# Attention with a mixture-of-experts side path on eight cores: queries loaded two superblocks ahead, four chunks cast straight to SBUF, a rotation in three operations, projections in two parts

### What does this kernel compute?

```python
# x: [8, 4096, 1024]; 16 heads of 64
def attn(x):
    Q, K, V = x @ Wq + bq, x @ Wk + bk, x @ Wv + bv
    Q, K = rope(Q), rope(K)
    # rope: even, odd columns over the whole width of 1024, then
    #   concat([even*cos - odd*sin, even*sin - odd*cos])
    Q, K, V = split into 16 heads
    S = where(causal, -inf, Q @ K^T)
    return (softmax(S / 8) @ V) @ Wo + bo

x = layernorm(x + attn(x))
# 2048 tokens (those of sequence 0) go through 8 experts, top 2:
ffn(x) = sum over chosen e of w_e * (swiglu(x @ gate_up[e] + b) @ down[e] + bd)
x = layernorm(x + ffn(x))
```

### Which lines change?

Four things change, and one goes with them. The queries of a superblock s are loaded at the start of s - 2 instead of s - 1 (those with the fourth buffer excepted). Chunks 2 and 3 of the input are cast straight into XT when its former chunk has been used, and all copies through DRAM are made after that. The rotation of a K or Q unit takes two products with a broadcast operand and one difference, instead of two products and two differences. Units K, Q, B and O are issued in two parts of eight matmuls in different slots, each with half the weight in the spreading of units over slots; between the parts a unit keeps its bank, and a row-maximum unit may come between. With these, the normalised side rows (H1) are cast by VectorE, transposed by TensorE (two new units T) and copied by ScalarE, instead of going through DRAM with eight transposing transfers.

```diff
-    PARTS = {"K": 1, "Q": 1, "Q2": 1, "V": 1, "B": 1, "O": 1, "G": 1, "D": 1, "S1": 1, "M": 1}
+    PARTS = {"K": 2, "Q": 2, "Q2": 1, "V": 1, "B": 2, "O": 2, "G": 1, "D": 1, "T": 1, "S1": 1, "M": 1}
...
-                        items.append((share, 8 if x.kind in ("K", "Q", "O", "B") else 4, (x, p, parts)))
+                        items.append((share, 1 if x.kind == "T" else 4, (x, p, parts)))
                         if p < parts - 1 and short and short[0][0] < share + (0.15 if s > 3 else 0.0):
                             items.append((share, 1, (short.pop(0)[1], 0, 1)))
...
-                longs += [(0.25, Unit("O", 3, 0)), (0.3, Unit("O", 3, 1))]
+                longs += [(0.25, Unit("O", 3, 0)), (0.3, Unit("O", 3, 1)), (0.6, Unit("T", 0)), (0.62, Unit("T", 1))]
...
     def pe_x(e, n):
-        if n < 2:
+        if n < 4:
             e.wait_ge(s_xs[n], 16)
         else:
-            e.wait_ge(s_xt[n % 2], 16 * (n // 2))
+            e.wait_ge(s_xt[n % 2], 16 * (n // 2 - 1))
...
+        if x.kind == "T":
+
+            e.wait_ge(s_hb, x.a + 1)
+            for k in range(8):
+                i = e.matmul(aux[:, 128 * k:128 * (k + 1)], H1[:, 1024 * x.a + 128 * k:1024 * x.a + 128 * (k + 1)],
+                             IDENT[:, :], start=True, stop=True)
+            i.then_inc(s_u, 1)
+            return
...
-            e.wait_ge(s_rope, 4 * r)
-        t2 = T[:, 0:2 * nq]
-        e.tensor_tensor(t2, EO[:, 0:2 * nq], tab[:, 0:2 * nq], ALU.mult).then_inc(s_rope, 1)
-        e.wait_ge(s_rope, 4 * r + 1)
-        e.tensor_tensor(st[:, 0:nq], t2[:, 0:nq], t2[:, nq:2 * nq], ALU.subtract).then_inc(s_rope, 1)
-        e.wait_ge(s_rope, 4 * r + 2)
-        e.tensor_tensor(t2, EO[:, 0:2 * nq], tab[:, nq:3 * nq], ALU.mult).then_inc(s_rope, 1)
-        e.wait_ge(s_rope, 4 * r + 3)
-        e.tensor_tensor(st[:, nq:2 * nq], t2[:, 0:nq], t2[:, nq:2 * nq], ALU.subtract).then_inc(s_rope, 1)
+            e.wait_ge(s_rope, 3 * r)
+        even, odd = (EO[:, nq * i:nq * (i + 1)].unsqueeze(1).to_broadcast([128, 2, nq]) for i in range(2))
+        st2, t2 = (a[:, 0:2 * nq].rearrange("p (a c) -> p a c", a=2) for a in (st, T))
+        tab2 = [tab[:, nq * i:nq * (i + 2)].rearrange("p (a c) -> p a c", a=2) for i in range(2)]
+        e.tensor_tensor(st2, even, tab2[0], ALU.mult).then_inc(s_rope, 1)
+        e.tensor_tensor(t2, odd, tab2[1], ALU.mult).then_inc(s_rope, 1)
+        e.wait_ge(s_rope, 3 * r + 2)
+        e.tensor_tensor(st2, st2, t2, ALU.subtract).then_inc(s_rope, 1)
...
         e.dma_start(XT[1][:, :], io["x0T"][1]).then_inc(s_xs[1], 16)
-        xcast(2)
         e.dma_start(WQ[0][:, :], io["wq"][0]).then_inc(s_wq[0], 16)
         e.dma_start(XQ, io["xqT"]).then_inc(s_xq, 16)
-        xcast(3)
+        for n in range(2, 4):
+            e.wait_ge(s_u, od.find[("V", n - 2, 1, 0, 0)].u + 1)
+            e.dma_start(XT[n - 2][:, :], io["x0T"][n]).then_inc(s_xs[n], 16)
         pool_weights(e, 1)
-        xcast(0)
-        xcast(1)
+        for i in range(4):
+            xcast(i)
         e.dma_start(FW[:, :], io["wo"]).then_inc(s_wo, 16)
...
             if qbuf(s) == 3:
                 at(od.begin[s - 7] + 1, "q", s)
             else:
-                at(od.begin[s - 1] + 1, "q", s)
+                at(od.begin[s - 2] + 1, "q", s)
```

More of the change, by code:

```diff
@@ L279, in build_program @@
     ctxs_d = dram("ctxs_d", [8, 128, 256], BF16)
-    h1_d = dram("h1_d", [NQ2, D], BF16)
     def sb(name, shape, dt):
@@ L328, in build_program @@
     XQ, H1T = HB[:, 0:2048], HB[:, 0:2048]
+    H1 = HB[:, 2048:4096]
     BVB, INTT, CXS = HB[:, 2048:3072], HB[:, 2048:4096], HB[:, 2048:4096]
@@ L354, in build_program @@
     s_wo = sem("wo_ld")
-    s_xs = [sem(f"xt_first{i}") for i in range(2)]
+    s_xs = [sem(f"xt_first{i}") for i in range(4)]
     s_xt = [sem(f"xt{i}") for i in range(2)]
@@ L366, in build_program @@
     s_fw = [sem(f"fw{i}") for i in range(4)]
-    s_h1d, s_h1t = sem("h1_st"), sem("h1_t")
+    s_hb, s_h1t = sem("h1_bf"), sem("h1_t")
     s_dnb = [sem(f"dnb{i}") for i in range(2)]
@@ L420, in pe_bank @@
             e.wait_ge(s_row, y.i + 1)
+        elif y.kind == "T":
+            e.wait_ge(s_h1t, y.i + 1)
         else:
@@ L489, in pe_waits @@
             e.wait_ge(s_fw[pc % 4], 16 * (pc // 4 + 1))
-            e.wait_ge(s_h1t, 128)
+            e.wait_ge(s_h1t, 2)
         else:
@@ L618, in build_program @@
     ffn_slot = last_d.slot + LAG
+    side_o = od.find[("O", 3, 1, 0, 0)]
     def dve_max(e, x):
@@ L820, in vector_program @@
                 dve_scale(e, x)
+            if k == side_o.slot + 5:
+                e.wait_ge(s_u, side_o.u + 1)
+                for u in range(2):
+                    e.wait_ge(s_on, u + 1)
+                    e.tensor_copy(H1[:, 1024 * u:1024 * (u + 1)],
+                                  ACC[:, 1024 * u:1024 * (u + 1)]).then_inc(s_hb, 1)
             if k == ffn_slot:
@@ L846, in act_unit @@
             if x.rope > 0:
-                e.wait_ge(s_rope, 4 * x.rope - 1)
+                e.wait_ge(s_rope, 3 * x.rope - 1)
             for half in range(2):
@@ L850, in act_unit @@
                              bias=BKQ[:, col + half:col + half + 1]).then_inc(s_eo, 1)
+        elif x.kind == "T":
+            e.wait_ge(s_u, x.u + 1)
+            e.activation(H1T.rearrange("p (k c) -> p k c", k=8)[:, :, 128 * x.a:128 * (x.a + 1)],
+                         aux[:, :].rearrange("p (k c) -> p k c", k=8), AF.Copy).then_inc(s_h1t, 1)
         elif x.kind == "V":
@@ L1054, in pool_program @@
                 else:
[L1055 to L1059, removed]
+                    e.wait_ge(s_hb, 2)
                     e.wait_ge(s_cf, 5)
@@ L1079, in sp_x @@
         pos = n % 4 if n < 16 else 7 - (n - 16) % 8
-        if n >= 2:
+        if n >= 4:
             e.wait_ge(s_xc[ci], 16)
@@ L1085, in sp_x @@
             y = od.find[("K", n - 2, 0, 0, 0)] if n - 2 < 16 else od.find[("Q", n - 2, 0, 0, 0)]
-            e.wait_ge(s_rope, 4 * y.rope + 3)
+            e.wait_ge(s_rope, 3 * y.rope + 2)
         e.dma_start(TAB[n % 2][:, :], io["tab"][g, pos]).then_inc(s_tab[n % 2], 16)
@@ L1093, in sp_rope @@
             n = x.a
-            e.wait_ge(s_rope, 4 * r + 4)
+            e.wait_ge(s_rope, 3 * r + 3)
             if n >= NSLOT:
@@ L1182, in sync_program @@
         side = od.find[("O", 3, 1, 0, 0)].slot
-        at(side + 7, "h1t", 0)
         for ex in range(NE):
@@ L1197, in sync_program @@
                 elif what == "tabq":
-                    e.wait_ge(s_rope, 4 * od.find[("Q2", x - 1, 0, 0, 0)].rope + 3)
+                    e.wait_ge(s_rope, 3 * od.find[("Q2", x - 1, 0, 0, 0)].rope + 2)
                     e.dma_start(TABQ[:, :], io["tabq"][x]).then_inc(s_tabq, 16)
@@ L1230, in sync_program @@
                     e.dma_start(out_d[r:r + 128, :], XN[o % 3][:, :]).then_inc(s_os[o % 3], 16)
[L1231 to L1237, removed]
                 elif what == "dnb":
```

### What did one profiled run look like?

How to read it: one execution, slowest core, us unless ns; L and a number is a source line. 1 busy time by engine, 2 the same in 40 slices (tenths; PEclk the granted TensorE clock), 3 DMA queues, 4 the chain that set the end, 5 groups by cost and what they waited for, 6 DMA issues and landing times.

```text
span 3666.0 us, 62638 instructions; the slowest of 8 cores (3625.9 to 3666.0 us)
## 1 busy us (share of the span) xinstructions
PE 2757.1 (75%) x14384; PEld 1296.3 (35%) x14384; DVE 1990.2 (54%) x2511; ACT 1773.8 (48%) x3677; POOL 237.1 (6%) x209
## 2 busy tenths in 40 slices
PE   3466667885888887888888777888887798877764
PEld 1234434332333343343333433433333333333321
DVE  4222246654766655666656546666665576554443
ACT  0122322353555554555555545655555576555543
POOL 0000000044000000000000000000000001001111
PEclk8788889898999998999999989999999999988877
DMA  9555422313222223222222312222222001111223
GB/s 151 115 118 126 99 80 91 99 45 78 53 38 52 57 72 71 47 62 47 39 57 51 76 45 57 61 47 39 57 51 59 24 24 37 53 58 63 77 87 108
DMA packets 105148, 244.65 MB, mean 67 GB/s; under 512 B 16100, under 2 KB 66180, under 8 KB 98052
## 3 DMA queue, kind: packets, MB, share of 16 engines
q0 software_dynamic: 18864, 82.85, 14.4%
q1 hardware_dynamic: 85972, 157.81, 13.4%
HBM read 273.64 MB, written 48.91 MB: 88 GB/s over the span
## 4 chain that ended last, share of the span: by engine, by line
PE 56%; DVE 17%; issue 11%; DMA 6%; ACT 5%; POOL 2%; SPq 1%; DVEq 1%; another core or an unknown queue 0%; ACTq 0%; POOLq 0%
PE AUX L447 12%; PE CTX L582 11%; PE S L563 10%; DVE MX L626 9%; PE AUX L516 8%; PE AUX L521 4%; PE AUX L534 3%; PE AUX L529 3%; ACT P L885 2%; DMA QP<-q_d 2%; PE AUX L540 2%; DVE CXB L686 2%; DMA XT<-xbf_d 1%; POOL XN L1069 1%; DVE XN L757 1%
## 5 line engine op out<-in xcount | busy, mean ns | idle before, releaser
L626 DVE TENSOR_REDUCE MX<-AUX 128x2 f32<-128x1024 f32 (+2 forms) x1200 | 1338.6, 1137 | 573.9 <-PE AUX L447 400.7
L885 ACT ACTIVATE P<-S 128x512 bf16<-128x512 f32 (+9 forms) x2560 | 1256.3, 534 | 654.8 <-PE S L563 380.5
L582 PE MATMUL CTX<-P,VP 128*128 128x512 bf16 (+9 forms) x2560 | 927.0, 364 | 374.1 <-ACT P L885 228.7
L447 PE MATMUL AUX<-KP,QP 128*128 128x512 bf16 (+2 forms) x2400 | 734.6, 381 | 335.1 <-DVE MX L626 128.4
L563 PE MATMUL S<-QP,KP 128*128 128x512 bf16 (+9 forms) x2560 | 928.0, 365 | 4.9 <-ACT P L885 0.7
L582 PEld LDWEIGHTS CTX<-P,VP 128*128 128x128 bf16 x2560 | 255.6, 100 | 747.8 <-issue 575.9
L447 PEld LDWEIGHTS AUX<-KP,QP 128*128 128x128 bf16 x2400 | 189.7, 99 | 723.1 <-issue 685.6
L563 PEld LDWEIGHTS S<-QP,KP 128*128 128x128 bf16 x2560 | 254.2, 99 | 289.2 <-issue 73.6
L849 ACT ACTIVATE EO<-AUX,BKQ 128x512 bf16<-128x512 f32 (+1 forms) x168 | 104.5, 673 | 439.6 <-PE AUX L516 430.0
L671 DVE TENSOR_TENSOR T<-EO,TAB 128x1024 bf16<-128x1024 bf16 x80 | 55.3, 691 | 436.9 <-ACT EO L849 436.6
L516 PE MATMUL AUX<-XT,WK 128*128 128x512 bf16 x768 | 199.7, 420 | 90.2 <-DMA XT<-xbf_d 55.2
(11 more groups left out here) (90 smaller groups left out, 1846.8 us busy)
## 6 DMA issues: line engine op xcount, KB each, us to landing
XT<-xbf_d SPq DMA_DIRECT2D x46, 1024.0 KB, 5.7
FW<-gu POOLq DMA_DIRECT2D x64, 512.0 KB, 5.2
TAB<-tab SPq DMA_DIRECT2D x48, 384.0 KB, 6.6
FW<-dn POOLq DMA_DIRECT2D x32, 512.0 KB, 5.1
XN<-x SPq DMA_DIRECT2D x32, 512.0 KB, 4.1
out<-XN SPq DMA_DIRECT2D x32, 512.0 KB, 2.9
KP<-ST SPq DMA_DIRECT2D x192, 64.0 KB, 2.0
QP<-q_d SPq DMA_DIRECT2D x32, 260.0 KB
```

The costliest lines, as they stand in the source:

```text
L447: i = e.matmul(aux[:, 512 * hh:512 * hh + cols], qp[:, qbuf(s), h, 128 * qt:128 * (qt + 1)], kp[:, n % NSLOT, h, 0:cols], start=True, stop ...
L582: e.matmul(CTX[:, c0:nq], vp[:, n % NSLOT, kt % 4, VO[h]:VO[h] + 128], P[t % 3][:, c0:nq], start=first, stop=last).then_inc(s_pv, 1)
L626: e.tensor_reduce(mx[:, m, 2 * p:2 * p + 2, qt, c], aux[:, :].rearrange("p (b n) -> p b n", b=2)[:, :, 0:cols], axis=AX.X, op=ALU.max).the ...
L885: e.activation(P[t % 3][:, c0:nq], S2[t % 3][:, c0:nq], AF.Exp, scale=0.125).then_inc(s_exp, 1)
```

### How long did it take before?

| what | value |
|---|---|
| time, median of 3 runs | 3663.51 us (3659.69 to 3808.41) |
| profiled execution, its time | 3667.69 us |
| its span on the slowest core (core 4) | 3666.0 us |
| TensorE matmuls busy | 2757.1 us, 75% |
| VectorE busy | 1990.2 us, 54% |
| ScalarE busy | 1773.8 us, 48% |
| GpSimd busy | 237.1 us, 6% |
| mean granted TensorE clock, core 4 | 0.914 |
| DMA engines' busy share in the first two fortieths of the span | 9 and 5 tenths |

### What did the forecast say?

TensorE was taken to set the pace over most of the span, busy 75% with mixed waits; 33, 26 and 25 us, and nothing for rotation and transposes, summed to 84 us, giving 3580 us, range 3525 to 3645 us.

### Did it help?

Run time went down by 2.7%.

The changed kernel takes 3565.69 us (median; 3556.06 to 3570.34), against 3664.43 us before. The ratio is 0.9731, with a 95% interval of 0.9704 to 0.9758: 99 us, or 2.7%, faster.

A forecast was written before the change was run, and what follows sets the result against it.

The forecast's parts named there:

- the 33 us forecast for the head: Before the first attention step: casting the fourth K projection's input chunk straight into its buffer saves 33 us.
- the transposes: Side rows transposed through TensorE: they replace a transfer that costs little, so the gain is nothing.
- That is worth 33 us: In the head: the fourth chunk landing at about 80 us instead of about 115.4 us shortens the time by 33 us.
- The queries, forecast at 26 us: After 560 us: loading one superblock earlier removes all but the longest of 47.8 us of TensorE's waits, 26 us net.
- The single wait of 19.7 us: TensorE's longest wait for queries after 560 us: put to a load the change leaves alone, so expected to stay.
- The projections in two parts, forecast at 25 us: About a hundred 16-matmul projections, split, give back some 0.25 us each of TensorE's waits for exponentials: 25 us.
- The way to the other side that I had priced at 120 us: Split projections leave row-maximum matmuls one buffer: 1.2 us exposed beside some hundred, 3700 us; slower by over 2%: chance 0.06.
- The rotation, forecast at nothing: On VectorE: 80 rotations at about three times 692 ns save 13 us of its work, and nothing in time.
- VectorE, which is not the limit there: At the rotations: VectorE does not set the pace, so its 13 us saved bring nothing.

### Why was the prediction right, and where it was not?

The time fell where the forecast put it, 3566 against 3580 us, and the sum came out near (99 against 84 us). The terms did not, so that the sum came near is in part luck: the 33 us forecast for the head were not there, and 30 us for the rotation were there that were forecast at nothing.

The main cause: three of the five edits carry the gain, each about a third. With the projections issued in one part again the kernel took 40.8 us more, with the queries loaded late again 31.2 us more, and with the rotation in four operations 30 us more. The direct casts and the transposes carry nothing that shows: a kernel without them and without the short rotation stood at 0.9836 of the time before, one with them and without the short rotation at 0.9823, with intervals that overlap.

The head, the time up to the first attention step, was forecast at 33 us for the direct casts (from 115.4 us to an estimated 80 us, which is 35) and gave nothing. The fourth chunk did land early, at 56 us instead of 115 us, but the first attention step began at 167.9 us instead of 167.0 us. The step that failed is "That is worth 33 us": I took the wait that ended last for the only one. Behind the chunk the rotated keys and queries still go out through DMA engines that the bulk casts keep full (their busy share is 0.88 to 1.05 between 60 and 146 us); a store of keys took 48.1 us and those of the queries 25.2 us, and TensorE waited 67.5 us for queries, where it had waited 55.2 us for the two later chunks and 16.6 us for queries. With the bulk casts held back, and the load of the fifth chunk with them, the stores landed in 2.6 and 1.9 us (medians) and the first step came 63.1 us earlier, which shows the cause; 43.4 us of that came back as waits of the superblock that follows. The Trainium skill, on its page "DMA: Bandwidth & Descriptors", section "Issuing engines are not separate DMA queues", says that transfers from different issuing engines run on the same 16 DMA engines and interleave; SyncE's small stores beside GpSimd's casts agree, at 12.6 against 2.6 us for 64 KB.

The queries, forecast at 26 us (47.8 us of waits less one of 19.7 us, which is 28, taken as 26 net): right in size, 31.2 us, wrong in place. The single wait of 19.7 us, which I put to a load that the change leaves alone, was one that it moves, and it vanished. It gave almost nothing, since TensorE then waited for the experts' first weights as long as it had waited for both: 26.4 us, against 12.5 + 13.5 us with the queries late. GpSimd issues those weights behind its own sums, 161.0 us after the start of superblock 4 with early queries and 161.9 us with late ones, so they do not come sooner with the queries. The gain came from the stages behind (a superblock is one round of four heads; there are 36): 16.4 us in superblocks 6 to 27 and 18.0 us in 28 to 35.

The projections in two parts, forecast at 25 us through fewer waits for exponentials: 40.8 us. The step of the prediction holds in kind, since that wait fell by 29.8 us in superblocks 6 to 27, from 112 times to 72. The way to the other side that I had priced at 120 us, row maxima that wait because a split projection holds its accumulator bank, was there too: TensorE's waits for row maxima rose by 18.1 us there and those for ScalarE to empty a bank by about 19 us, which is more than the split had saved. So TensorE's idle time did not shrink; its busy time fell, by 47.4 us for the same matmuls. In superblocks 6 to 27, where it fell by 20.9 us, the clock is not the reason: the mean record of a matmul lasts 328.5 and 327.6 ns at mean clocks of 0.971 and 0.973. The matmuls stand closer together: 757 pauses between records instead of 810, and 1358 instead of 1591 starts over 230 ns after the one before. In superblocks 0 to 3 both changed: 213 pauses instead of 269, and a mean clock of 0.89 instead of 0.87.

The rotation, forecast at nothing, was worth 30 us. The step that failed is "VectorE, which is not the limit there". VectorE is busy 55% of the changed kernel's span, and 62% in superblocks 6 to 27 (1151.57 of 1861.3 us), yet TensorE's largest waits in that stage are for VectorE's row maxima (107.8 us) and context copies (96.9 us), so a rotation that stands before one of these in VectorE's program delays TensorE. I also counted only the operations and left out the idle time between them: a rotation took 2.56 us ((55.4 + 55.3 + 34.0 + 34.0 + 25.7 of idle) / 80) and takes 2.20 us, 29 us less over 80 rotations. Cutting it into twelve pieces without any new wait, for 26.2 us more of VectorE in that stage, cost 33.8 us there, so VectorE's time alone has this price.

Part of the gain is TensorE's clock. Its granted clock has two levels, 1.2 and 2.4 GHz, and the mean rose in every stage behind the head: from 0.87 to 0.89 in superblocks 0 to 3, 0.92 to 0.93 in 4 and 5, 0.96 to 0.97 in 6 to 27 and 0.87 to 0.88 in 28 to 35. Of 102.8 us that the four stages lost, 73.6 us is busy time of TensorE, which holds shorter records as well as records that stand closer. With the rotation put back the wait for row maxima in superblocks 6 to 27 grew by 10.8 us, and 15.6 us of busy time came on top; there the records got longer, 330.5 instead of 327.6 ns, at a mean clock of 0.963 instead of 0.973, while the pauses did not become more (751 and 757). The Trainium skill, on its page "TensorE: Matmul & The Clock Gate", section "HAM oscillation — how this bites in real kernels", describes a kernel that waits for a DMA at every tile, whose TensorE has its clock lowered in the wait and starts the next tile slow. The rows agree in direction, for waits on VectorE; how much of the 73.6 us is clock was not measured by itself, as no run kept the waits and held the clock.

### What carries over to other kernels?

An engine that is half idle can still be on the path: look at what TensorE waits for in the stage, and price that engine's time there at one for one or a little more (here 33.8 us of the stage for 26.2 us of VectorE), idle time between its operations included. Before a wait is booked as gain, ask what ends next behind it, on the same DMA engines and on other engines' queues; here a load that came 60 us earlier and a wait of 19.7 us that vanished were both worth about nothing. When a schedule is evened out, compare TensorE's busy time by stage as well as its waits, and ask of a smaller busy time whether the matmuls' records got shorter, which is the clock, or stand closer together, which is the schedule.

### What did the runs show of the hardware?

- Small stores from SyncE's queue slow down beside bulk casts from GpSimd's queue: 64 KB landed in 12.6 us (median; 48.1 us for the one on the chain) against 2.6 us. Stores of 32 KB behind a 1 MB load on their own queue as well landed in 25.2 against 1.9 us.
- Short VectorE operations without a wait between them overlap: 320 operations on 128x256 columns, whose records last 293 ns on average, took 73.5 us of busy time, 230 ns each.
- A VectorE product with an operand broadcast over the middle dimension took as long as one with plain operands: 689 against 691 ns for 1024 columns.
- The same 8271 matmuls were busy 1544.91 us before and 1504.84 us after, with the mean granted clock at 0.96 and 0.97, a mean record of 331.9 and 327.6 ns, and 799 and 757 pauses between records: TensorE's busy time depends on how closely the matmuls follow one another, and not only on how long each lasts.
